# Layer 1's values spread over their heads through DRAM, with a second load queue and another order of work

**Profile.** How to read it: one execution, slowest core, us unless ns; L and a number is a source line. 1 busy time by engine, 2 the same in 40 slices (tenths; PEclk the granted TensorE clock), 3 DMA queues, 4 the chain that set the end, 5 groups by cost and what they waited for, 6 DMA issues and landing times.

```text
span 363.5 us, 6454 instructions; the slowest of 8 cores (357.8 to 363.5 us)
## 1 busy us (share of the span) xinstructions
PE 309.0 (85%) x2430; PEld 222.3 (61%) x2430; DVE 220.3 (61%) x489; ACT 179.2 (49%) x487; POOL 121.2 (33%) x128
## 2 busy tenths in 40 slices
PE   1698999999689999989997799995887968797893
PEld 1575665765435767746545568882666746586681
DVE  1446654734447335958975456999877996484203
ACT  0366859767634676545492214444324634354342
POOL 5045446452407550260243052005013752260200
PEclk9999999999959999999999699999699999999998
DMA  6998910000000000000000000000000000000001
GB/s 146 276 311 228 311 41 1 3 2 0 2 0 1 3 0 2 0 2 0 3 0 3 0 0 2 0 2 2 0 3 0 2 3 2 0 2 2 0 0 60
DMA packets 6511, 12.82 MB, mean 35 GB/s; under 512 B 3408, under 2 KB 5584, under 8 KB 5968
## 3 DMA queue, kind: packets, MB, share of 16 engines
q1 hardware_dynamic: 6480, 12.40, 12.2%
HBM read 11.87 MB, written 0.52 MB: 34 GB/s over the span
## 4 chain that ended last, share of the span: by engine, by line
PE 60%; DVE 17%; ACT 11%; issue 8%; POOL 2%; DMA 2%; SPq 0%; DVEq 0%; ACTq 0%; POOLq 0%
PE psum L478 8%; PE psum L519 7%; PE psum L536 7%; PE psum L501 6%; ACT p L885 5%; PE psum L790 4%; PE psum L797 4%; PE psum L542 4%; DVE av L1346 3%; PE psum L484 2%; PE psum L472 2%; PE psum L644 2%; PE psum L759 2%; DVE nm L1238 2%; DMA fold_w<-in_wts_dram 2%
## 5 line engine op out<-in xcount | busy, mean ns | idle before, releaser
L1084 POOL TENSOR_TENSOR p<-p,rs 128x512 f32<-128x512 f32 x64 | 65.6, 1045 | 106.3 <-DVE rs L1246 106.1
L885 ACT ACTIVATE p<-psum,nm 128x256 f32<-128x256 f32 x128 | 59.4, 479 | 28.8 <-DVE nm L1238 25.3
L1238 DVE TENSOR_REDUCE nm<-psum 128x2 f32<-128x512 f32 x64 | 41.9, 682 | 29.4 <-PE psum L478 26.6
L501 PE MATMUL psum<-wts,p 128*128 128x128 f32 x256 | 40.4, 285 | 3.9 <-ACT pt L842 3.1
L478 PE MATMUL psum<-c_n,q 64*128 64x256 f32 x128 | 37.7, 422 | 4.1 <-ACT q L867 2.4
L501 PEld LDWEIGHTS psum<-wts,p 128*128 128x128 f32 x256 | 27.8, 142 | 21.4 <-issue 13.2
L842 ACT ACTIVATE pt<-psum 128x512 f32<-128x512 f32 x48 | 28.3, 601 | 20.6 <-PE psum L501 20.4
L478 PE MATMUL psum<-c_w,q 64*128 64x256 f32 x128 | 37.6, 423 | 0.3 <-ACT p L885 0.3
L519 PE MATMUL psum<-pt,v 128*64 128x256 f32 x256 | 32.7, 388 | 0.5 <-DVE pt L1255 0.5
L478 PEld LDWEIGHTS psum<-c_n,q 64*128 64x128 f32 x128 | 23.1, 198 | 8.6 <-issue 3.1
L885 ACT ACTIVATION_READ_ACCUMULATOR p<-psum,nm 128x1 f32 x128 | 26.9, 210 | 0.0
(11 more groups left out here) (203 smaller groups left out, 617.0 us busy)
## 6 DMA issues: line engine op xcount, KB each, us to landing
wts<-in_wts_dram SPq DMA_DIRECT2D x1, 3072.0 KB, 19.5
wts<-in_wts_dram SPq DMA_DIRECT2D x1, 2240.0 KB, 16.7
wts<-in_wts_dram SPq DMA_DIRECT2D x1, 1664.0 KB, 9.2
wts<-in_wts_dram SPq DMA_DIRECT2D x1, 1536.0 KB, 10.1
fold_w<-in_wts_dram SPq DMA_DIRECT2D x2, 384.0 KB, 5.8
x_n<-in_x_dram SPq DMA_DIRECT2D x4, 128.0 KB, 4.6
c_n<-in_ctx_dram SPq DMA_DIRECT2D x4, 128.0 KB, 5.1
c_w<-in_ctx_dram SPq DMA_DIRECT2D x4, 128.0 KB, 5.2
```

The source lines that it names most:

```text
L501: last = tr(turn_bank(i)[:, kt * C + qt * P:kt * C + (qt + 1) * P], p0[:, i % 4, qt, kt * P:(kt + 1) * P], ident)
L885: last = A(p0[:, i % 4, qt, :], use_banks(u)[e][:, qt * C:(qt + 1) * C], ACT.Exp, bias=nm0[:, i % 8, qt:qt + 1], accum_out=rs0[:, i % 8, q ...
L1084: GT(p, p, rs0[:, i % 8].unsqueeze(2).to_broadcast([P, 2, C]), ALU.mult).then_inc(l0_div, 1)
L1238: V.tensor_reduce(nm0[:, i % 8, :], two(use_banks(u)[e]), AX, ALU.max, negate=True).then_inc(l0_max, 1)
```

**Old kernel.**

| | us |
|---|---|
| median of 3 runs | 365.13 (363.07 to 365.53) |
| the profiled execution | 365.37 |
| its span on the slowest core (core 3) | 363.5, others 357.8 to 362.5 |
| TensorE / VectorE / ScalarE / GpSimd busy | 309.0 / 220.3 / 179.2 / 121.2 |
| mean granted TensorE clock | 0.964 on core 3, 0.972 to 0.982 on the others |
| landing of a 256 KB store of the output | 2.2 |

**Task.**

```python
# layer 0: 8 heads, channels = 64, positions = 256
xn  = (x - mean(x, (1, 2))) * rsqrt(var + eps) * gamma + beta
att = softmax(q(xn) * scale @ k(ctx) * scale);  x = x + Wo @ (att @ v(ctx)) + bo
# layer 1: 32 heads of 8, state = ctx
xa = ln(x);  sx = shifted(xa) - xa
t  = tanh((xa + sx * maa_x) @ maa_w1);  m = einsum('blfd,fdc->blfc', t, maa_w2)
xw, xk, xv, xr, xg = (xa + sx * (maa_i + m_i) for i in 'wkvrg')
w = exp(-exp(time_decay + tanh(xw @ decay_w1) @ decay_w2))
r, k, v, g = xr @ Wr.T, xk @ Wk.T, xv @ Wv.T, silu(xg @ Wg.T)
def step(s, inp):                       # over the 64 positions
    a = k_l[..., :, None] * v_l[..., None, :]
    out = einsum('bhs,bhst->bht', r_l, faaaa * a + s)
    return a + w_l[..., None] * s, out
x = x + (groupnorm(y) * g) @ Wo.T;  x = x + sigmoid(xr2 @ fWr.T) * (relu(xk2 @ fWk.T)**2 @ fWv.T)
# layer 2: self attention, cross attention to ctx (16 heads), MLP of 1024 with gelu
# layer 3: one-head attention to ctx:  x + alpha * (softmax(q k / sqrt(256)) @ v) @ Wo.T
```

**Patch.** The values of a group are stored to a DRAM tensor, and 16 loads for each group, each repeating a row over the 8 partitions of its head, write them into `av`, where `outer` multiplies them by the keys in place. The `spread` matmuls, their matrix and their PSUM banks go. The values' mix and projection come before the keys'. Three projections of `ctx` no longer take turns with `spread` and get a bank each. The first weights and `cols` are loaded from ScalarE's queue, with an `Exp` on a small tile behind them; layer 0's norms are streams of their own. In the part of layer 0 that uses two banks for turned tiles, every second copy goes to VectorE instead of every fourth. `TURNS` has new lists for all engines.

```diff
-TURNED_BY_ACT = [i % 4 != 3 for i in range(len(HEADS))]
+TURNED_BY_ACT = [i % 2 == 0 if i < G_HEADS else i % 4 != 3 for i in range(len(HEADS))]
...
+        values = nc.dram_tensor("values", (NG, CT, S1, P // S1, TOK), F32, kind="Internal").ap()
...
             samples(0, x_n, x, ld_x[0])
-            weights(fold_w[:, 0:N_QK], 0, N_QK, ld_qk)
             weights(wts[:, 0:N_WTS0 - N_FOLD], N_FOLD, N_WTS0, ld_id)
-            sp.dma_start(cols[:], cols_d).then_inc(ld_cols, 16)
...
             for g in range(NG):
+                sp.wait_ge(*at(g, "rkv", 1))
+                for c in range(CT):
+                    sp.dma_start(values[g, c].rearrange("t h x -> (t h) x"), vT[g][:, c, :]).then_inc(v_out, 16)
+
+                sp.wait_ge(*at(g, "mix_p", 5))
+                sp.wait_ge(*at(g, "decw_p", 1))
+                sp.wait_ge(v_out, 32 * (g + 1))
+                for j in range(4):
+                    for t in range(4 * j, 4 * j + 4):
+
+                        sp.dma_start(av[g][:, t // S1, t % S1].rearrange("p b l -> p (b l)")[:, 1:TOK],
+                                     values[g, t // S1, t % S1].unsqueeze(1).to_broadcast([P // S1, S1, TOK])[:, :, 0:TOK - 1]).then_inc(v_in[g][j], 16)
...
-                channel_major(g, R[g][0], "Wk", mix[g][:, 1], "rkv_p")
+                channel_major(g, R[g][0], "Wv", mix[g][:, 1], "rkv_p")
...
-                channel_major(g, R[g][1], "Wv", mix[g][:, 2], "rkv_p")
+                channel_major(g, R[g][1], "Wk", mix[g][:, 2], "rkv_p")
...
-                def spread(k):
-                    pe.wait_ge(*(at(g, "wkv_a", k - 1) if k >= 2 else at(g, "rkv", 3)))
-                    for i in range(2):
-                        last = mm(R[g][1 + k % 2][:, i * TOK:(i + 1) * TOK], w("spread", 2 * (k % 4) + i), vT[g][:, k // 4, :], start=True, stop=True)
-                    last.then_inc(on(g, "spread_p"), 1)
...
+                channel_major(g, R[g][0], "ca_k", ctxT[g], "ctx_p")
+                yield
+                values_by_parity(g, R[g][1], "ca_v", ctxT[g], "ctx_p")
+                yield
+                pe.wait_ge(fold_a, 4)
+                channel_major(g, R[g][2], "x_k", ctxT[g], "ctx_p")
...
+            act.dma_start(fold_w[:, 0:N_QK], wts_d[:, 0:N_QK]).then_inc(ld_qk, 16)
+            act.dma_start(cols[:], cols_d).then_inc(ld_cols, 16)
+            act.wait_ge(const_p, 1)
+
+            A(warm[:], nhalf[:], ACT.Exp)
...
-                dve.wait_ge(ld_s0[g], 64)
-                for t in range(CT):
-                    last = V.tensor_copy(av[g][:, t, :, :, 0], s0t[g][:, :, t, :].rearrange("p b s -> p s b"))
-                step(last)
...
                 def outer(k):
-                    dve.wait_ge(*at(g, "spread_p", k + 1))
-                    vb = R[g][1 + k % 2].rearrange("p (s b l) -> p s b l", s=2, l=L)[:, :, :, 0:L - 1]
+                    s4 = slice(4 * (k // 2 % 2), 4 * (k // 2 % 2) + 4)
+                    if k == 0:
+                        dve.wait_ge(ld_s0[g], 64)
+                    if k % 2 == 0:
+                        dve.wait_ge(v_in[g][k // 2], 64)
+                        V.tensor_copy(av[g][:, k // 4, s4, :, 0], s0t[g][:, :, k // 4, s4].rearrange("p b s -> p s b")).then_inc(on(g, "wkv_a"), 1)
+                    a2 = av[g][:, k // 4, 2 * (k % 4):2 * (k % 4) + 2, :, 1:L]
...
-                    V.tensor_tensor(av[g][:, k // 4, 2 * (k % 4):2 * (k % 4) + 2, :, 1:L], vb, kk, ALU.mult).then_inc(on(g, "wkv_a"), 1)
+                    V.tensor_tensor(a2, a2, kk, ALU.mult).then_inc(on(g, "wkv_a"), 1)
```

More of the change, by code:

```diff
@@ L90 @@
     dech_p=1, dech=1, decw_p=1, decw=1, rkv_p=4, rkv=3, eg=1, silu=1,
-    ruk=1, ruk_p=1, bonus=1, spread_p=8, wkv_a=8, wkv_s=8, wkv_r=8 - sum(R_BY_POOL), wkv_p=sum(R_BY_POOL), wkv_yp=2, wkv_y=2,
+    ruk=1, ruk_p=1, bonus=1, wkv_a=12, wkv_s=8, wkv_r=8 - sum(R_BY_POOL), wkv_p=sum(R_BY_POOL), wkv_yp=2, wkv_y=2,
     ctx_p=4, ctx_k=1, ctx_x=3,
@@ L103 @@
 OWN = ("ln_var", "ln_rstd", "ln_xh", "ln_T", "ln_out", "plus", "s_p", "mskd", "mbias", "sub", "pexp", "pt_p", "pt_a", "pt_v",
-       "av_p", "cx", "cxT_p", "cxT", "ao_p", "ao", "qkv_p", "q_T", "rkv_p", "ctx_p", "ctx_x", "gn_p")
+       "av_p", "cx", "cxT_p", "cxT", "ao_p", "ao", "qkv_p", "q_T")
 TURNS = dict(
     tensor=(
[12 rows of a table removed]
[12 rows of a table added]
     ),
     scalar=(
[8 rows of a table removed]
[8 rows of a table added]
     ),
     gpsimd=(
-        (0, 1), (1, 7), (0, 1), (1, 29), (2, 1), (1, 3), (2, 2), (1, 1), (2, 1), (1, 2), (2, 1), (1, 5), (2, 1), (1, 17), (2, 1), (3, 7), (2, 6),
-        (3, 1), (2, 2), (3, 1), (2, 4), (3, 5), (2, 2), (3, 8),
+        (0, 2), (1, 38), (2, 1), (1, 4), (2, 3), (1, 2), (2, 1), (1, 2), (2, 1), (1, 18), (3, 2), (2, 1), (3, 5), (2, 7), (3, 1), (2, 5), (3, 1),
+        (2, 1), (3, 1), (2, 1), (3, 12),
     ),
     vector=(
[11 rows of a table removed]
[12 rows of a table added]
     ),
@@ L189, in program @@
         st_out = new_sem("st_out")
+        v_out = new_sem("v_out")
+        v_in = [[new_sem(f"v_in{g}_{j}") for j in range(4)] for g in range(NG)]
+        values = nc.dram_tensor("values", (NG, CT, S1, P // S1, TOK), F32, kind="Internal").ap()
         class Steps:
@@ L233, in program @@
         nhalf = sb("nhalf", PAIRS)
+        warm = sb("warm", PAIRS)
         selfm = sb("selfm", L)
@@ L400, in _ @@
             for g in range(NG):
+                sp.wait_ge(*at(g, "rkv", 1))
[8 more added lines that the diff above has]
+                                     values[g, t // S1, t % S1].unsqueeze(1).to_broadcast([P // S1, S1, TOK])[:, :, 0:TOK - 1]).then_inc(v_in[g][j], 16)
+            for g in range(NG):
                 sp.wait_ge(*at(g, "xo", 1))
@@ L423, in l0_fold @@
                 yield
[L424 to L429, removed]
                 pe.wait_ge(ld_vo, 16)
@@ L442, in l0_fold, with l0_means @@
                 yield
[L443 to L446, removed]
+            def l0_means():
+                pe.wait_ge(ld_id, 16)
+                for g in range(NG):
+                    for k in range(2):
+                        pe.wait_ge(l0_stat, 2 * g + k + 1)
+                        mm(stats[g][:, 2 * k:2 * k + 2], w("mean64"), st0[:, :, 6 + k], start=True, stop=True).then_inc(l0_mean, 1)
+                        yield
             def banks_free(u):
@@ L656, in gather @@
                     last.then_inc(on(g, "wkv_yp"), 1)
[L659 to L662, removed]
-                        pe.wait_ge(ld_w[2], 16)
-                        pe.wait_ge(*at(g, "bonus", 1))
-                        channel_major(g, R[g][0], "ca_k", ctxT[g], "ctx_p")
-                        yield
-                    elif k == 3:
-                        pe.wait_ge(*at(g, "ctx_k", 1))
-                        values_by_parity(g, R[g][0], "ca_v", ctxT[g], "ctx_p")
-                        yield
-                    elif k == 5:
-                        pe.wait_ge(fold_a, 4)
-                        pe.wait_ge(*at(g, "ctx_x", 1))
-                        channel_major(g, R[g][0], "x_k", ctxT[g], "ctx_p")
-                        yield
-                pe.wait_ge(*at(g, "ctx_x", 2))
+                pe.wait_ge(ld_w[2], 16)
+                pe.wait_ge(*at(g, "bonus", 1))
+                channel_major(g, R[g][0], "ca_k", ctxT[g], "ctx_p")
+                yield
+                values_by_parity(g, R[g][1], "ca_v", ctxT[g], "ctx_p")
+                yield
+                pe.wait_ge(fold_a, 4)
+                channel_major(g, R[g][2], "x_k", ctxT[g], "ctx_p")
+                yield
+                pe.wait_ge(*at(g, "ctx_k", 1))
                 for b2 in range(2):
@@ L832, in main @@
                 yield from layer3(g)
-            in_turns((l0_fold(), l0_scores(), l0_turn(), l0_values(), main(0), main(1)), TURNS["tensor"])
+            in_turns((l0_fold(), l0_scores(), l0_turn(), l0_values(), main(0), main(1), l0_means()), TURNS["tensor"])
         @block.scalar
@@ L936, in layer1 @@
                 act.wait_ge(*at(g, "rkv_p", 1))
-                copy(flat(kT[g]), R[g][0], on(g, "rkv"))
+                copy(flat(vT[g]), R[g][0], on(g, "rkv"))
                 yield
@@ L949, in layer1 @@
                 act.wait_ge(*at(g, "rkv_p", 2))
-                copy(flat(vT[g]), R[g][1], on(g, "rkv"))
+                copy(flat(kT[g]), R[g][1], on(g, "rkv"))
                 yield
@@ L965, in layer1 @@
                     r = slice(L * e, L * e + L)
-                    last = A(vbd2[g][r, :, :, e, 0:D2], R[g][0][r].rearrange("p (b h d) -> p b h d", b=G, d=D2), ACT.Copy)
+                    last = A(vbd2[g][r, :, :, e, 0:D2], R[g][1][r].rearrange("p (b h d) -> p b h d", b=G, d=D2), ACT.Copy)
                 last.then_inc(on(g, "ctx_x"), 1)
@@ L969, in layer1 @@
                 act.wait_ge(*at(g, "ctx_p", 3))
-                copy(flat(xk[g]), R[g][0], on(g, "ctx_x"))
+                copy(flat(xk[g]), R[g][2], on(g, "ctx_x"))
                 yield
@@ L1047, in main @@
                 yield from layer3(g)
```

(31 more changed lines are left out.)

**Effect.** The edit cost 3.5% of the run time.

| | us |
|---|---|
| before, median | 365.33 (363.07 to 365.59, 4 runs) |
| after, median | 378.07 (377.15 to 403.55, 4 runs) |
| ratio | 1.0348, 95% interval 1.0289 to 1.0407 |
| the profiled execution, its span on the slowest core | 377.15, 375.4 |

The kernel became slower by 3.5%, where 356.6 us and a gain of 2.4% were forecast.

What follows compares the result with a forecast made beforehand. The prediction took TensorE to set the pace until 195 us, with VectorE nearly as busy during group 1's scans. Its terms summed as 365.1 - 6.5 - 2 - 1 + 1 = 356.6 us, between 350 and 364.

Steps and rivals of the forecast that it cites:

- TensorE sets the pace until 195 us, so 6.9 us of removed matmuls bring 6.5: Group 0, until 195 us: nearly all of the 6.9 us of TensorE work removed per group reaches the end, -6.5 us.
- The loads stay ahead: Group 1's outer products: four loads land near 226.5 us, first use 226.69; later quarters need 2.5 us against VectorE's 4.7.
- Group 1 gains only 2 us, as VectorE is nearly as busy: Group 1's scans: TensorE busy 29.0 of 30 us, VectorE 25.9; only earlier TensorE work for group 0's attention gains, -2 us.
- The start brings 1 us: Kernel start: table load of 1.28 us leaves the first copy's way, first weights no longer queue behind samples; -1 us.
- The even split of copies costs nothing, 1 us is set aside for waits in the reordered lists: Copies moved from ScalarE to VectorE, which had room: 0; new waits in the reordered lists: +1 us.
- The strongest way to be slower: VectorE stands at the loads for 8 us in both groups, 372.6 us: First outer products: slow-landing repeated reads stall VectorE, 365.1 - 8.5 + 16 = 372.6 us; slower by over 1% given 0.12.

**Why the prediction was wrong.**

The forecast was 356.6 us. In the first comparison the kernel went from 365.33 to 378.07 us (ratio 1.0348, 1.0289 to 1.0407). Two causes add up.

**The new order of steps behind layer 0 takes back the gain.** On cores without the lower clock told of next, the median span is 362 us, against 360.2 to 360.8 before. Layer 0 ends 14.4 us earlier, and the rest takes 17.0 us more (one core's traces). With nothing changed but the order of steps from 228 us on, put back to that of the old kernel, these cores took 348.8 to 348.9 us: 13 us less, and the kernel took 359.48 us where the kernel before took 365.47 and the changed kernel 374.03. That is shown. The largest part, 8.6 us on the core looked at, is on VectorE, which after the last scan first does 7 us of group 0's self attention, while the 0.68 us multiplication that group 1 waits for stands behind it; group 1 is the group that ends last. Where the other 5.0 us lie among the four engines' lists is not shown.

**A lower clock on pairs of cores.** From 226 us on, four cores in the profiled execution were granted 0.8125 of the full clock, and took 372.0 to 375.4 us where the others took 358.8 to 363.6. Since the slowest core counts, that is 12 us of the 12.7 measured. It doesn't need the loads: in a kernel that leaves them out it came too, in 4 of 12 executions; whether they make it more frequent was not measured. What sets it off is not settled. The changed kernel met it in 10 of 11 executions, the one before in 9 of 33, the variant with the old late order in 8 of 10, and that variant with matmuls put back in 5 of 10, so it is met more often with the change; that the change brings it on isn't shown, since the same instructions up to 226 us ran with it and without it. Where it stayed away once, the new kernel took 365.95 us: no change, not a gain.

Point by point:

- *TensorE sets the pace until 195 us, so 6.9 us of removed matmuls bring 6.5.* The size was right only together with the new order: with matmuls of the same number and size put back, layer 0 became 6.1 us longer. But removed in the old order, with the loads and the values ahead of the keys and the rest as before, they brought nothing: the kernel took 369.26 us against 364.52. In layer 0 they had filled a wait for the chain of maximum and exponential, and the idle 3.05 us in their place let the clock fall to half for 6.8 us. A busy share of 0.91 to 0.93 was read as a queue that moves up; part of it was filling.
- *The loads stay ahead.* Right but for fractions of a microsecond: a load landed 2.8 us after its issue (median), VectorE waited for none in the profiled execution of the first comparison, and the kernel without any loads was as slow (362.1 against 362.15 us). Group 1's first outer product followed VectorE's step before it without a gap. The margin was small: its four loads were issued from 198.76 us on at 0.63 us each, so the last landed near 203.5 us (an estimate from the median), and VectorE turned to the values at 204.53. In the second profile of the same kernel three cores waited 0.3 to 0.5 us for loads, in the other variants with loads some cores up to 1.7.
- *Group 1 gains only 2 us, as VectorE is nearly as busy.* Probably too low as a term: where the order was good, putting the matmuls of both groups back cost 13.2 us, of which 6.1 fell to layer 0 and 7.1 behind it; some 3 of these 7.1 may come from the places where they were put. In the kernel as changed nothing of it showed.
- *The start brings 1 us.* The first scores started 2.2 us earlier on the mean of the eight cores (3.1 us on core 6, at 14.9 instead of 18.0), as the norm's matmuls no longer stood behind the folding of the biases. Whether any of it reached the end isn't shown: with the matmuls put back and this start kept, the cores without the lower clock took 361.95 us, against 360.15 before.
- *The even split of copies costs nothing, 1 us is set aside for waits in the reordered lists.* The second half of this is the step that failed; the split was not tested alone. The lists for all four engines had been rewritten down to the end of the kernel, and they were priced as 1 us unread. They cost 13. Walking VectorE's list past group 1's last scan would have shown group 0's masks ahead of the multiplication by r.
- *The strongest way to be slower: VectorE stands at the loads for 8 us in both groups, 372.6 us.* Near the time by luck, wrong in cause: no wait for loads came near 8 us.
- The clock of 0.81 was in no term, and it added 12 us to the slowest core. The profile of before shows none of it.

**What to carry to other kernels.**

Where each engine's work is in a fixed order, a change that rewrites that order is first a change of order: write down, for the group that ends last, which foreign steps stand ahead of each of its steps on the slowest-moving engine, and price those. Matmuls in a stretch where TensorE is busy 91 to 93% may be fillers of another chain's wait; taking them out pays only if the order lets something else move in, and an idle gap there can cost the clock as well. And compare cores, not only the median: 12 of the 12.7 us lay on cores of a lower clock, while the 13 us that the order costs stand out only between cores of the same clock.

**What the hardware showed beside.**

**A clock between the two levels.** The granted clock knew 1.0, 0.5 and, on some cores, 0.8125. But for dips to 0.5 it held to the end once it had begun, at 226 us in the kernel after, and at 269, 294 and 308 us in two variants; it came on pairs of cores (0 and 1, 2 and 3, 4 and 5, 6 and 7), and in the profiled execution after it was on two cores of each die while their neighbours kept the full clock. A matmul of 128x256 took 437 ns there and 379 ns at full clock (medians of the MLP's second product on cores 5 and 6). The Trainium skill, in "TensorE: Matmul & The Clock Gate", Part 1, "Seeing it yourself", tells of a peak-current limiter at 13/16 of the clock for a whole die once three of its cores run dense matmuls. The level agrees, 13/16 is 0.8125; the reach differs, and here the measurement decides: it fell on one, two or three pairs of cores or, in three executions of the first comparison by their mean clocks, on all four, and the profiled execution of before ran all eight cores without it.

**VectorE beside GpSimd.** With the values in SBUF the outer product has both inputs there. Beside a GpSimd multiplication it was stretched once to 1.51 us, from 0.67 in the median, and the GpSimd pair took 2.56 us instead of 2.04; when it read PSUM it stayed between 0.65 and 0.68 us in all 16, beside such a multiplication too. The Trainium skill, in "SBUF — State Buffer", "Who interferes with whom", says that a VectorE instruction with two SBUF inputs contends with a GpSimd instruction that reads SBUF; the traces agree.
